# One more wait in a stream of indirect gathers: the third gather of a chunk waits for the rows of the chunk ahead

## The diff under test

GpSimd gets one more wait in every chunk. Ahead of the third gather (`r == 2`) of chunk `c` it waits until all five gathers of the chunk ahead have landed: chunk `c - 1` of the same tile, or, for chunk 0, chunk 4 of the tile ahead (`s_rows[-1]`). The first chunk of the first tile has no such wait. A `sem_inc` on a semaphore that nobody waits for follows the wait, as it does at the chunk's start.

```diff
                         k = c * CR + r
                         paced = u * S + k
 
+                        if r == 2 and quad.on(u, int(c == 0)):
+                            for v in quad.reach(lambda q: 16 * CR * (QT * q + u + (c > 0))):
+                                pool.wait_ge(s_rows[c - 1], v)
+                                pool.sem_inc(s_go["pool"], 1)
+
                         if paced:
                             pool.wait_ge(s_pace, paced)
                         nc.gpsimd.indirect_dma_start(
```

## The program it belongs to

```python
# layer 0
scores = where(adj != 0, -arange(N), -inf)
vals, idx = top_k(scores, 25)
feats = where(valid, x[idx], -inf)            # 25 rows of 256 floats for each node
agg = feats.max(axis=2)
agg = where(degree <= 25, maximum(agg, 0), agg)
x = layernorm(x + relu(concat([x, agg]) @ W0 + b0))
# layer 1
h = einsum('bnd,hde->bhne', x, W1)
weight = leaky_relu(sum over types t of (adj == t) * (e_src[t] + e_dst[t]))
attention = softmax(where(adj == 0, NEG, weight))
x = layernorm(x + headnorm(relu(attention @ h + bias) + h))
```

## Where the time went without the edit

| what | value |
|---|---|
| GpSimd busy | 3417.8 us (71%) |
| VectorE busy | 3970.7 us (82%) |
| TensorE busy | 3434.3 us (71%) |
| ScalarE busy | 2184.7 us (45%) |
| queue of the gathers (software_dynamic) | 153600 packets, 419.64 MB, 29.8% of 16 engines |
| other loads and stores (hardware_dynamic) | 110546 packets, 236.66 MB, 13.9% |
| start of the first and the last gather | 45.3 and 4514.2 us |
| DMA share in 2494.00 to 2496.50 us | 0.39, 105 GB/s |
| DMA share in 2499.00 to 2501.50 us (an adjacency tile is loading) | 0.94, 372 GB/s |
| idle time of VectorE at L873 ended by gathered rows | 369.8 us in 182 waits |

### Its profile

One profiled execution on the slowest core, in us unless ns is written; L12 is line 12 of the kernel. 1 busy time (PEld: TensorE's weight loads), 2 busy tenths in 40 slices (PEclk: granted clock), 3 DMA queues, 4 the chain that ended last, 5 costly groups with the idle time before them and its releaser, 6 DMA issues.

```text
span 4823.4 us, 57926 instructions
## 1 busy us (share of the span) xinstructions
PE 3434.3 (71%) x12546; PEld 1490.2 (31%) x12546; DVE 3970.7 (82%) x12445; ACT 2184.7 (45%) x4674; POOL 3417.8 (71%) x3204
## 2 busy tenths in 40 slices
PE   2333377777777777777777777777777777777897
PEld 1222233333333333333333333333333332333332
DVE  5555688888888888888888888888888888888687
ACT  4433444445454544544454454545444554443312
POOL 4777777777777777777777777777777777777300
PEclk9555588888888888888888888888888888888998
DMA  4444444444444444444444444444444444444200
GB/s 133 143 134 141 141 136 149 146 143 149 143 143 145 145 153 143 149 144 139 149 147 152 144 148 146 154 135 156 143 150 143 145 151 136 155 143 128 63 26 31
DMA packets 264400, 658.75 MB, mean 137 GB/s; under 512 B 62161, under 2 KB 128978, under 8 KB 247762
## 3 DMA queue, kind: packets, MB, share of 16 engines
q0 software_dynamic: 153600, 419.64, 29.8%
q1 hardware_dynamic: 110546, 236.66, 13.9%
HBM read 605.73 MB, written 50.33 MB: 136 GB/s over the span
## 4 chain that ended last, share of the span: by engine, by line
DMA 58%; issue 21%; POOL 13%; PE 5%; DVE 2%; POOLq 1%; ACT 0%; SPq 0%; DVEq 0%; ACTq 0%
DMA rows<-in_x_dram,idx 58%; POOL rows L513 13%; PE acc L1290 2%; PE pT L1290 2%; DVE uv L854 0%; POOLq L505 0%; DVE rmax L873 0%; DVE stf L975 0%; POOLq L506 0%; SPq L398 0%; DVE top L739 0%; PE pT L1213 0%; PE acc L1213 0%; DMA wcat<-in_L_gnn_W_dram 0%; DVE key_b L741 0%
## 5 line engine op out<-in xcount | busy, mean ns | idle before, releaser
L513 POOL DMA_INDIRECT rows<-in_x_dram,idx x3200 | 3417.6, 1068 | 1097.1 <-DMA rows<-in_x_dram,idx 956.9
L1290 PE MATMUL acc<-uv,hs 128*65 128x512 f32 x3840 | 1968.0, 657 | 151.3 <-DVE uv L854 150.9
L854 DVE SCALAR_TENSOR_TENSOR uv<-rq,qinv,maskT 128x512 f32<-128x512 f32 x1920 | 1411.8, 740 | 50.0 <-PE acc L1290 43.3
L1290 PEld LDWEIGHTS acc<-uv,hs 128*65 128x65 f32 x3840 | 538.5, 153 | 1292.5 <-issue 1042.1
L873 DVE TENSOR_TENSOR rmax<-rmax,rows 128x1280 f32<-128x1280 f32 x384 | 572.3, 1490 | 272.5 <-DMA rows<-in_x_dram,idx 271.0
L562 ACT ACTIVATE stage<-pT 128x1024 bf16<-128x1024 f16 x256 | 263.0, 1028 | 383.5 <-PE pT L1179 264.9
L1268 PE MATMUL pA<-id,xh 128*128 128x128 f32 x256 | 73.9, 383 | 501.2 <-DVE xh L836 501.2
L663 ACT ACTIVATE x1T<-pA 128x256 f32<-128x256 f32 x128 | 49.0, 383 | 810.0 <-PE pA L1268 810.0
L1258 PE MATMUL pB<-w_sb,xaT 128*128 128x256 f32 x1024 | 327.8, 477 | 116.7 <-DVE pad L756 70.4
L1245 PE MATMUL pA<-id,xt 128*128 128x128 f32 x256 | 64.4, 340 | 439.7 <-DVE agg L885 439.3
L1258 PEld LDWEIGHTS pB<-w_sb,xaT 128*128 128x128 f32 x1024 | 236.1, 237 | 204.3 <-issue 87.0
(11 more groups left out here) (129 smaller groups left out, 4455.3 us busy)
## 6 DMA issues: line engine op xcount, KB each, us to landing
adj_sb<-in_adj_dram SPq DMA_DIRECT2D x128, 1024.0 KB
rows<-in_x_dram,idx POOLq DMA_INDIRECT x3200
xh_dram<-xh SPq DMA_DIRECT2D x128, 256.0 KB, 2.3
xr<-xh_dram SPq DMA_DIRECT2D x64, 512.0 KB, 5.3
xt<-in_x_dram SPq DMA_DIRECT2D x128, 128.0 KB
out_dram<-xr SPq DMA_DIRECT2D x32, 512.0 KB
w_sb<-in_L_gnn_W_dram SPq DMA_DIRECT2D x1, 512.0 KB
wcat<-in_L_gnn_W_dram SPq DMA_DIRECT2D x2, 128.0 KB
```

The lines of the kernel that those rows point to most:

```text
L513: nc.gpsimd.indirect_dma_start(rows[:, c, r * C:(r + 1) * C], None, x_rows, bass.IndirectOffsetOnAxis(ap=idx[u][:, k:k + 1], axis=0), engi ...
L854: stt = nc.vector.scalar_tensor_tensor(uv[k][:, i, :], score_banks(quad, pair)[i][:], inv, m, ALU.max, ALU.mult)
L1290: last = nc.tensor.matmul(attend_banks(quad, pair)[i][0:HW, :], hs[:, (1 - quad.par) * JT + jt, h, :], uv[k][:, i, :], start=(jt == 0), st ...
```

## Timing with the edit

Change in run time: +6.4%.

The changed kernel takes 5134.96 us (5120.2 to 5139.59, 8 runs) against 4821.57 us (4819.09 to 4826.52, 8 runs): the ratio is 1.0644, with a 95% interval of 1.0633 to 1.0656. It is 313 us slower. The forecast was 4935 us, within 4845 to 5030; the direction held, the size did not. The profiled execution took 5113.91 us, 21 us less than that median, with a span of 5112.0 us, so the traces differ by 288.6 us.

The account below looks back on a forecast made before the run. The prediction took GpSimd's stream of 3200 gathers to bound all but the last 305 us. Waits adding 0.9 us per tile over 128 tiles, 115 us all on the path, gave 4935 us, range 4845 to 5030.

Parts of the forecast that it names:

- GpSimd's gathers set the end: For all but the last 305 us, 3200 gathers on GpSimd bound the kernel; whatever stops a gather is added to the end.
- A wait on rows that have landed is free: Third gather in a quiet stretch: the wait costs nothing, its semaphore increment hidden behind the running gather.
- The time that the wait gives the rows: From a chunk's last gather's end to the next chunk's third gather: 2.80 us at the earliest before the wait matters.
- The one collision that had been read: Gather ended at 2496.64, not landed before about 2501.4; the gather that would wait began at 2499.44: 2.0 us lost.
- The cause is the load of the adjacency tile: One 1 MB load per tile, lasting about 4 us, makes rows land too late for the wait.
- The cost per tile: Waits on GpSimd's path: 0.9 us per tile, an estimate between 0 and 2.0 us; 115 us over 128 tiles.
- with loads that fall less badly: Adjacency loads in other tiles were taken to hurt less than the 2.0 us seen, hence 0.9 us per tile.
- one wait in five is hit: Of each tile's waits, one in five is hit, since one adjacency load of about 4 us comes with every tile.
- The way to a faster kernel, shorter gathers: Rival: delayed gathers avoid stretches of 1.3 to 2 us gathers, a third of that excess goes; near 4750 us; faster 0.07.

Follow-up runs that it names:

- run 19: Not a label but a count: the unchanged kernel before, run 19 times beside the experiments, 4817 to 4844 us.

## Review

### Why the direction was right and the size was not

**GpSimd's gathers set the end: right.** GpSimd's idle time ahead of the gathers grew by 302.6 us and its busy time fell by 14.4; the sum is the 288 us by which the profiled spans differ. Nothing was given back later: the last gather starts 288 us later, and the stretch behind it is as long as before. VectorE and ScalarE are busy as long as before within 10 us. TensorE is busy 96 us longer (3530.0 against 3434.3 us) at a mean granted clock of 0.81 instead of 0.84, but this added nothing to the end: its share of the chain that ended last is 4%, before it was 5%.

**A wait on rows that have landed is free: right.** With each wait moved to rows of two chunks ahead, which had landed long before, the same instructions gave 4831.55 us, 1.0013 of the kernel before (4826.21 us beside it). In the changed kernel 451 of the 639 waits show no gap beyond 0.30 us.

**The time that the wait gives the rows: 0.80 us too long.** The forecast gave the rows 2.80 us, the time from the end of the last gather of a chunk to the third gather of the next. The semaphore updates in the traces show that GpSimd's next gather begins 0.80 us after the rows have landed, so they must land within 2.00 us. Quiet rows do, by 0.2 us (1.8 us). The one collision that had been read was measured at VectorE's wake, 2501.42 us, and gave 2.0 us. The rows had landed at 2501.30, and with 0.80 us more the loss there would be 2.7 us.

**The cause is the load of the adjacency tile: right, and it is the main cause.** The forecast blamed that load for rows that land late, and so do the runs. With that load cut from 1 MB to 0.125 MB in both kernels the waits cost 48.7 us (4866.41 against 4817.75 us), with the full load 313 us (5134.96 against 4821.57 us). So some 265 us of 313, or 84%, hang on the load of 1 MB that shares the DMA engines with the gathers. In a case looked at, the DMA engines' busy share was 0.89 to 0.94 while it ran, and the rows landed 4.95 us after their gather had ended on GpSimd, against 1.8 us in a quiet stretch. The Trainium skill, in "DMA: Bandwidth & Descriptors", section "Queues, rings and completion order", says that each DMA engine takes turns between the queues it has work for, a whole packet at a time; by that rule the gathers' own queue doesn't spare them the wait behind a load's packets. This case agrees in that the rows, which come by a queue of their own, land late under the other queue's load; how turns were taken inside an engine no run here shows.

**The cost per tile: wrong, and this is the step that failed.** The one case that had been read gave 2.0 us, and the forecast averaged it down to 0.9 us per tile, "with loads that fall less badly", 115 us in all. The measured sum is 301.1 us over 128 tiles, 2.35 us per tile. Three things make the difference.

First, a hit was the usual case: 104 of 128 tiles are hit at the third gather of chunk 2, for 209.6 us or 2.0 us a hit. That this mean equals the 2.0 us read is luck, since the case read was one of the later landings, and read 0.7 us short. Nothing in the trace of the kernel before spoke for fewer or milder hits. Its semaphore updates tell when each chunk's rows landed. With the 0.80 us added that the changed kernel shows, the third gather of chunk 2 begins too early for its rows in 105 tiles, by 209 us together, and with the other chunks it is 274 us; by this estimate the time would be 5095 us. The load falls on the same wait so often because its issue keeps step with the gathers: 85 of 125 loads are issued between the starts of the fourth and the fifth gather of chunk 1, and 70 in the kernel before. Even with the 2.0 us left as read, in each of 128 tiles, the sum would have been 256 us and the time 5077 us.

Second, "one wait in five is hit" left out the other four: they have 84 of the 188 hits and 91 us. The 50 of them in chunk 0, 52.8 us, all come within 9 us of the issue of a 256 KB store, and 26 of them, 45.3 us, also of a 512 KB load.

Third, the delays shift the pattern: without the wait of chunk 2 the kernel took 4890.8 us, 64 us more than the one before, so the other waits cost 64 us alone and 91 us beside it.

**The way to a faster kernel, shorter gathers: it did not come.** The forecast had named delayed gathers that run shorter as its strongest rival, with 4750 us. The gathers took 1064 ns in the mean instead of 1068, 14 us in all.

**How the cost depends on the wait's place: as the mechanism says.** Put ahead of the fourth gather, the wait gives the rows 1.25 us more; taking that from each of the 188 gaps (from the shorter ones all that they have) leaves 106 us, and the kernel took 107 us more than the one before (4933.63 against 4826.21 us).

### What to carry to other kernels

A wait that joins an engine to a transfer's landing is priced by the latest landing that recurs, not by the quiet one: look in the trace for the other large transfer that shares the DMA engines, and read how late the rows land under it. Add the time from the landing to the engine's next instruction, 0.80 us here. In a periodic kernel a collision seen once can be the usual case (here 104 of 128 tiles); look at the other periods before averaging it down. On the engine that sets the end, each such microsecond is added whole, and it can move later work under transfers that it used to miss.

### What was not expected of the hardware

Gathers and a 1 MB load issued at about the same time don't merely share the bandwidth. Rows of a 128 KB gather that ended on GpSimd 1.5 us after the load's issue landed 4.95 us later, just after the load itself. With a 0.125 MB load in the same place they landed 2.0 us after the gather's end, and the third gather after it started without delay. The packets in the trace of the changed kernel show how little the gathers get in. The load comes in 128 packets of 8 KB, a gather's rows in 32 of 4 KB. In the middle of the 125 loads (from about the 26th to the 102nd packet of each, 199 us in all) 1015 packets of gathers began, 5.1 in a us, against 20 in a us over the whole span. Which engine a packet ran on the records don't tell, and how the delay splits between the queues and the memory behind them stays open.

GpSimd's next gather begins 0.80 us after the rows for which it waits have landed. VectorE, in the row read of the kernel before, woke 0.12 us after its rows had (2501.30 to 2501.42). What fills the 0.80 us no run here shows; the wait's own instruction, the increment behind it and the wait for the gather before it all lie in it.

The execution time of the changed kernel spreads over 20 us in 8 runs (5120 to 5140 us), that of the kernel before over 8 us beside it (4819 to 4827 us). But the kernel before, run 19 times beside the experiments, spread over 27 us (4817 to 4844 us), so this doesn't show that the change widens the spread.
